# An opening by halves of tokens, and W21's product moved behind W11's, in a fused recurrent block on eight cores

## The chip, the cores and the metric

The kernel runs on the eight cores of one Trainium2 chip. Each core computes its own part and they don't exchange data; cores 0 to 3 are one die, 4 to 7 the other. The time is the device time of the slowest core in microseconds. Five engines work side by side on each core: TensorE (PE) multiplies matrices, VectorE (DVE), ScalarE (ACT) and GpSimd (POOL) do the rest, SyncE (SP) issues most DMAs. They meet at semaphores.

## The reference

```python
xn = layernorm(x)                          # (2, 16384, 1024), eps 1e-5
u = xn @ W_in.T + b_in
h_t = exp(lambda_log) * h_(t-1) + gamma * u_t   # along the sequence
s = h @ W_out.T + b_out + xn
g = silu((silu(xn @ wg.T) * (xn @ wu.T)) @ wd.T)   # wg, wu, wd: integers / 127, hidden size 3072
out = x + s * g
```

## The kernel before

A core owns 4096 tokens of one sequence and reads 256 tokens ahead of them to warm up the recurrence. It works through eight tiles (k = 1 to 8) of 512 tokens. A tile goes through the projection with W_in and the scan, then the gate and up products in 12 groups of 256 hidden columns (`group`), then the product with W_out, then the down stage with wd. Matmuls are in f16, sums in f32. From tile 2 on, each 2x2 product of blocks is done in Strassen-Winograd form, seven products rather than eight, with sums of weights and of activations made by the other engines.

**The order of the work** is written out by hand: each engine has one program, a list of instructions with waits on semaphores, and runs it strictly in order. A wait holds everything behind it on that engine. SP issues its DMAs in the same way, so a DMA can stand behind a wait that has nothing to do with it.

**The opening.** SP issues four loads of 128 rows of x (L1107), then the weights of group 0 (one load of 1 MB, L1110), of groups 1 to 3, and each further group when VectorE has used an older one. For each of the four row tiles VectorE makes the statistics (`bn`, L748; `aggr`, L759), ScalarE the square root (L566), VectorE the reciprocal and the scaled mean (`rstd`, L766 and L768), which it does for tile j-1 behind the statistics of tile j, and ScalarE the normalisation into xnb (`ln_apply`, L581). TensorE transposes each tile (L294) into four PSUM banks. When all four are done, ScalarE loads the table of Silu and copies out banks 0 and 2 (L589), VectorE banks 1 and 3 (L775), to xnbT. Then TensorE does group 0 as four products of eight matmuls of 512 tokens (`plain_group`, L366). GpSimd makes a difference of weights of each group (`weight_diff`, L1226), VectorE two sums (`weight_sums`, L804 and L806), ScalarE's queue stores them for the later tiles (L617). GpSimd's queue loads the warm tokens, b_out, W_in (behind its difference of group 4) and others. Ahead of group 7 TensorE transposes the warm tokens (L306), which ScalarE has normalised.

**The down stage** (`down`, tiles 2 to 8) is seven products in this order, named by Q: Q4 (banks 2 and 3), Q1 with W11 (banks 4 and 5), Q6 (banks 6 and 7), Q2 with W21 added into banks 4 and 5, Q7 (6 and 7), Q5 (0 and 1), Q3 with W22 added into 0 and 1. Each is 2 x 12 matmuls of 512 columns (L497). Four blocks of weights, T1 to T4, stay in wdfull. W11, W21 and W22 are loaded in each tile: W11 into wbuf[0], W21 into wbuf[1] (`stream_down`, L1124 and L1126), W22 over W21 (`stream_last`, L1131) when Q2 has ended. Between Q1 and Q2 ScalarE copies the banks of Q1 to pu (`down_copy`, L658), since U2 = Q1 + Q6 is needed apart. On ScalarE the copies stand behind the square root and the four normalisations of the next tile (L581). VectorE's order is h_sum 3, U2 (two adds), `residual` (four adds), then the subtraction for Q3 (L927) which waits for Q2, then the adds for Q7, Q5 and Q3, with the token sums of the next tile between them and `fourth_sum(k+1)` (L834), which waits for the next tile's first weights, between the last two adds.

SP's order in the down stage is: W11, W21, first piece of W_in (`stream_in`, L1118), four transposes of the next tile (L1101, each behind its normalisation), second piece of W_in (waits for Q1), the three loads for group 0 of the next tile (L1183, L1190, L1193), W22 (waits for Q2), third piece of W_in (waits for Q7), and the loads for group 1 (wait for Q3). The results go through ScalarE's Silu (L691) and GpSimd's `combine` (L1294, L1296), eight blocks a tile.

## Time and profile before

| | |
|---|---|
| time, median of 3 runs | 1159.59 us (1157.73 to 1163.81) |
| the profiled execution | 1165.65 us, span of its slowest core, core 4, 1164.1 us |
| spans of cores 0 to 7 | 1160.2, 1155.7, 1151.1, 1156.3, 1164.1, 1158.1, 1159.1, 1155.4 us |
| TensorE busy on core 4 | 1125.8 us, 97% of the span |
| VectorE, GpSimd, ScalarE busy | 67%, 58%, 31% |
| TensorE's first transpose, first matmul of group 0 | 10.97 us, 19.60 us |
| DMA, mean | 220 GB/s |

The profile is one execution. The span runs from the first to the last instruction of a core, and 1.5 us of the measured time lie around it. Times in it are in microseconds from the span's start unless another unit stands beside them. L386 is line 386 of the kernel. PE is TensorE's matmuls, PEld its loads of the stationary operand, SPq the queue of SyncE, POOLq that of GpSimd. A matmul of 512 columns is shown as 0.38 us, though the next begins 0.216 us after it: matmuls overlap.

### The profile page before, as it was taken

How to read it: one execution, taken by the hardware profiler on the slowest of the kernel's cores; microseconds unless marked ns; L12 is line 12 of the kernel's file. 1: busy time of each engine (PE TensorE's matmuls, PEld its weight loads, DVE VectorE, ACT ScalarE, POOL GpSimd, SP SyncE). 2: the span in 40 equal slices, each digit the busy share in tenths (PEclk: the TensorE clock that was granted, in tenths of full speed). 3: DMA queues.
4: the chain of work that ended last, by engine and by line, in shares of the span. 5: the costliest groups of instructions: out<-in, count | busy, mean ns of one | idle time of the engine just before them, and what ended most of it. 6: DMA issues, size and time to landing. Idle time of an engine off the chain costs nothing.

```text
span 1164.1 us, 23087 instructions; the slowest of 8 cores (1151.1 to 1164.1 us)
## 1 busy us (share of the span) xinstructions
PE 1125.8 (97%) x7544; PEld 736.9 (63%) x7544; DVE 778.5 (67%) x1030; ACT 365.2 (31%) x687; POOL 672.7 (58%) x588
## 2 busy tenths in 40 slices
PE   4999999899999999999999999999999999999997
PEld 2444445787458864688437884488744886468843
DVE  4463857788776676766757667766676667776663
ACT  4143032232333323333313333233233331433311
POOL 3261158785258844587364872758535875458736
PEclk9999999999999999999999999999999999999999
DMA  8999960998659868699567885667865776767723
GB/s 290 238 322 249 252 178 8 268 257 266 183 176 257 258 196 218 201 258 260 179 171 246 262 267 152 236 228 250 280 165 189 248 259 210 217 208 256 233 84 127
DMA packets 86934, 256.10 MB, mean 220 GB/s; under 512 B 36384, under 2 KB 36384, under 8 KB 81568
## 3 DMA queue, kind: packets, MB, share of 16 engines
q1 hardware_dynamic: 82128, 231.24, 64.5%
q0 software_dynamic: 2096, 13.89, 5.5%
q10 hardware_dynamic: 2592, 9.48, 2.1%
q8 instruction: 63, 1.03, 0.4%
q14 instruction: 55, 0.45, 0.1%
HBM read 223.39 MB, written 28.31 MB: 216 GB/s over the span
## 4 chain that ended last, share of the span: by engine, by line
PE 86%; DMA 7%; DVE 3%; issue 1%; ACT 1%; POOLq 1%; SPq 1%; DVEq 0%; ACTq 0%
PE pb L386 41%; PE pb L497 17%; PE pb L339 10%; PE pb L366 6%; PE pb L441 6%; DMA wbuf<-wd_t 5%; PE pb L477 4%; PE pb L431 2%; DMA wbuf<-sums 1%; DVE guT L782 1%; DMA xbuf<-xe 1%; DVE u L974 0%; POOLq L1295 0%; POOLq L1298 0%; ACT guT L600 0%
## 5 line engine op out<-in xcount | busy, mean ns | idle before, releaser
L386 PE MATMUL pb<-tsum,wbuf 128*128 128x256 f16 x2688 | 322.5, 273 | 1.5 <-DMA wbuf<-sums 1.5
L386 PEld LDWEIGHTS pb<-tsum,wbuf 128*128 128x128 f16 x2688 | 262.4, 98 | 34.8 <-issue 1.8
L386 PE MATMUL pb<-xnbT,wbuf 128*128 128x256 f16 x2016 | 248.9, 273 | 2.7 <-DVE u L974 1.1
L386 PEld LDWEIGHTS pb<-xnbT,wbuf 128*128 128x128 f16 x2016 | 196.3, 98 | 29.6 <-issue 5.2
L1294 POOL TENSOR_TENSOR c<-c,s_sb 128x512 bf16<-128x512 bf16 x64 | 92.6, 1447 | 167.9 <-ACT c L691 158.7
L1243 POOL TENSOR_TENSOR wbuf<-wbuf 128x1024 f16<-128x1024 f16 x77 | 163.8, 2128 | 5.7 <-DMA wbuf<-wgb_t 4.9
L1251 POOL TENSOR_TENSOR hbT<-c,silu 128x256 f16<-128x256 f32 x84 | 56.4, 672 | 162.9 <-ACT silu L625 162.9
L625 ACT ACTIVATE silu<-c 128x256 bf16<-128x256 f32 x252 | 104.5, 415 | 127.5 <-DVE c L974 123.8
L974 DVE SCALAR_TENSOR_TENSOR c<-pb,pu 128x512 f32<-128x512 f32 x168 | 116.2, 692 | 16.3 <-PE pb L386 14.4
L497 PE MATMUL pb<-wbuf,hbT 128*128 128x512 f16 x504 | 113.9, 383 | 9.2 <-DMA wbuf<-wd_t 9.2
L974 DVE SCALAR_TENSOR_TENSOR pu<-pb,pu 128x512 f32<-128x512 f32 x84 | 58.0, 690 | 87.5 <-ACT pu L631 81.5
L782 DVE TENSOR_TENSOR_SCAN guT<-lam_sb,carry,guT 128x512 bf16<-128x512 f32 x64 | 97.3, 1552 | 28.6 <-ACT guT L600 28.1
L625 ACT ACTIVATE silu<-pb 128x256 bf16<-128x256 f32 x84 | 32.3, 384 | 224.2 <-PE pb L386 205.4
L1296 POOL TENSOR_TENSOR xbuf<-xbuf,c 128x512 f32<-128x512 f32 x64 | 90.0, 1406 | 9.9 <-issue 1.0
L497 PEld LDWEIGHTS pb<-wbuf,hbT 128*128 128x128 f16 x504 | 49.4, 99 | 71.1 <-issue 13.9
L366 PE MATMUL pb<-xnbT,wdfull 128*128 128x512 f16 x384 | 87.3, 391 | 1.4 <-ACT xnbT L589 1.4
L339 PE MATMUL pb<-xnbT,hbT 128*128 128x512 f16 x384 | 83.9, 379 | 0.0
L497 PE MATMUL pb<-wdfull,hbT 128*128 128x512 f16 x336 | 74.8, 379 | 0.0
L974 DVE SCALAR_TENSOR_TENSOR c<-pb,u 128x512 f32<-128x512 f32 x84 | 58.1, 692 | 19.7 <-issue 16.4
L366 PEld LDWEIGHTS pb<-xnbT,wdfull 128*128 128x128 f16 x384 | 38.4, 100 | 49.5 <-issue 6.9
L974 DVE SCALAR_TENSOR_TENSOR u<-pb,pu 128x512 f32<-128x512 f32 x84 | 58.1, 692 | 14.7 <-issue 12.6
L600 ACT ACTIVATE guT<-pb,bgam_sb,gam_sb 128x512 bf16<-128x512 f32 x64 | 49.8, 777 | 57.0 <-PE pb L339 57.0
(119 smaller groups left out, 1336.4 us busy)
## 6 DMA issues: line engine op xcount, KB each, us to landing
wbuf<-sums SPq DMA_DIRECT2D x84, 768.0 KB, 5.4
wbuf<-wgb_t SPq DMA_DIRECT2D x84, 512.0 KB, 5.1
wbuf<-wd_t SPq DMA_DIRECT2D x21, 1536.0 KB, 10.7
wbuf<-wga_t SPq DMA_DIRECT2D x84, 256.0 KB, 4.6
out<-xbuf SPq DMA_DIRECT2D x31, 512.0 KB, 8.4
wdfull<-wgu_t SPq DMA_DIRECT2D x12, 1024.0 KB, 14.3
xbuf<-xe SPq DMA_DIRECT2D x6, 2048.0 KB, 12.4
sums<-wbuf ACTq DMA_DIRECT2D x12, 768.0 KB, 9.0
```

The lines of the kernel that those rows point to most:

```text
L339: ins = eng.matmul(pb[b0 + ec % 2][:, 0:tw], w[:, at + ec * 128:at + ec * 128 + 128], rhs, start=(kc == 0), stop=(kc == NK - 1))
L366: ins = eng.matmul(bank[i][:, :], w[:, col:col + 128], xnbT[:, kc * T:(kc + 1) * T], start=(kc == 0), stop=(kc == NK - 1))
L386: ins = eng.matmul(bank[:, half * 256:half * 256 + 256], w[:, half * 512 + kc * 128:half * 512 + kc * 128 + 128], rhs(kc), start=(first an ...
L441: ins = eng.matmul(bank[:, 0:512], a(c), b(c), start=(first and c == 0), stop=(c == 3), skip_group_check=True)
L497: ins = eng.matmul(pb[bank + m][:, 0:512], a(c, m), b(c), start=(first and c == 0), stop=(c == 11), skip_group_check=True)
L625: eng.activation(silu[:, col:col + 256], src[:, 0:256], AF.Silu, scale=scale).then_inc(s_a, 1)
L782: eng.tensor_tensor_scan(buf[:, ec * tw:(ec + 1) * tw], lam_sb[:, ec:ec + 1].broadcast_to([128, tw]), buf[:, ec * tw:(ec + 1) * tw], init, ...
L974: eng.scalar_tensor_tensor(dst[:, :], bank[:, :], HSC, u[:, :], ALU.mult, ALU.add).then_inc(s_d, 1)
L1243: eng.tensor_sub(slot(G, S4), slot(G, A12), slot(G, S2)).then_inc(s_s4, 1)
L1251: eng.tensor_mul(h4[:, i, 1, c + 1], c22[:, 256:512], silu[:, 768:1024]).then_inc(s_l, 1)
L1294: eng.tensor_mul(gslab[i % 4][:, 0:w], gslab[i % 4][:, 0:w], s_sb[:, blk])
L1296: eng.tensor_add(xbuf[p][:, blk], xbuf[p][:, blk], gslab[i % 4][:, 0:w]).then_inc(s_comb, 1)
```

## The change

The title names its two parts; other small edits go with them.

**The opening.** SP's loads are now two row tiles of x, ident, the first half of group 0's weights (A11 and A12, with a semaphore of their own), the other two row tiles, the other half of group 0's weights, then groups 1 to 3. The reciprocal and scaled mean of a row tile come right behind its statistics. TensorE transposes two row tiles, does the first 256 tokens of group 0's first two products, transposes the third, does the first 256 tokens of the other two products, transposes the fourth, and then does the second 256 tokens of all four. Group 0 so takes 64 matmuls of 256 tokens rather than 32 of 512. The copies from PSUM are made by halves too: ScalarE's first pair stands ahead of the third square root, VectorE's first pair behind the third tile's rstd. eps is set by GpSimd rather than loaded; ident is loaded by SP; ScalarE's four small loads come behind the opening.

**The down stage.** Q2 comes third and Q6 fourth. ScalarE's two copies stand behind the first and the second normalisation. VectorE's subtraction for Q3 comes ahead of the U2 adds. SP issues W22 ahead of the three loads for group 0 of the next tile.

```diff
...
 HSC = 2.0 ** -14
+EPS = 1e-5
...
 NTW = 3 + 12
-Q4, Q1, Q6, Q2, Q7, Q5, Q3 = range(7)
+Q4, Q1, Q2, Q6, Q7, Q5, Q3 = range(7)
...
 R_C22, R_C12, R_C21 = range(1, 4)
-E_U2, E_S4, E_U3A, E_C21A, E_U3B, E_C21B, E_C22A, E_C22B, E_C12A, E_C12B = 1, 3, 4, 5, 6, 7, 8, 9, 10, 11
+E_S4, E_U2, E_U3A, E_C21A, E_U3B, E_C21B, E_C22A, E_C22B, E_C12A, E_C12B = 1, 2, 4, 5, 6, 7, 8, 9, 10, 11
...
     ident_h = di("ident", [128, 128], F16)
-    eps_h = di("epsv", [128, 1])
...
     s_eps, s_id, s_set, s_bout = sem("s_eps"), sem("s_id"), sem("s_set"), sem("s_bout")
+    s_w0a = sem("s_w0a")
...
-    n_tr = lambda k, q: q + 1 if k == 1 else 5 + q
-    n_tev = lambda k, i: i + 1 if k == 1 else 3
+    n_tr = lambda k, q, h=1: 4 * h + q + 1 if k == 1 else 9 + q
+    n_tev = lambda k, i, h=1: 2 * h + i + 1 if k == 1 else 5
...
         return xbuf[k % 2][:, :].rearrange("p (j c) -> p j c", c=D)
+    def tr_dst(q, h):
+        return xnbT[:, q * D:(q + 1) * D].rearrange("p (c t) -> p c t", t=T)[:, :, h * 256:(h + 1) * 256]
+
+    def tr_src(q, h):
+        return pbh[4 + q][:, :].rearrange("p (c t) -> p c t", t=T)[:, :, h * 256:(h + 1) * 256]
...
     def tensor_prog(eng):
-        def transpose_first():
-            for j in range(4):
-                eng.wait_ge(s_ln, n_ln(1, j))
-                for kc in range(NK):
-                    ins = eng.transpose(
-                        pbh[4 + kc // 2][:, (kc % 2) * T + j * 128:(kc % 2) * T + (j + 1) * 128],
-                        xnb[:, j * D + kc * 128:j * D + (kc + 1) * 128],
-                        ident_sb[:, :])
-                    if j == 3 and kc % 2 == 1:
-                        ins.then_inc(s_tr, 1)
+        def transpose_first(j):
+            eng.wait_ge(s_ln, n_ln(1, j))
+            for kc in range(NK):
+                ins = eng.transpose(
+                    pbh[4 + kc // 2][:, (kc % 2) * T + j * 128:(kc % 2) * T + (j + 1) * 128],
+                    xnb[:, j * D + kc * 128:j * D + (kc + 1) * 128],
+                    ident_sb[:, :])
+                if j % 2 == 1 and kc % 2 == 1:
+                    ins.then_inc(s_tr, 1)
+
+        def first_half(i, h):
+
+            lo, hi = (F_A21, F_A22) if i >= 2 else (F_A11, F_A12)
+            for kc in range(NK):
+                if i == 0 and kc % 2 == 0:
+                    eng.wait_ge(s_tev_v if kc % 4 else s_tev_a, n_tev(1, kc // 4, h))
+                w = first(0, hi if kc >= 4 else lo)
+                col = (i % 2) * 512 + (kc % 4) * 128
+                ins = eng.matmul(
+                    pb[i][:, h * 256:(h + 1) * 256], w[:, col:col + 128],
+                    xnbT[:, kc * T + h * 256:kc * T + (h + 1) * 256],
+                    start=(h == 0 and kc == 0), stop=(kc == NK - 1),
+                    skip_group_check=True)
+            if h == 1:
+                ins.then_inc(s_p, 1)
+
+        def start_up():
+            eng.wait_ge(s_id, 16)
+            transpose_first(0)
+            transpose_first(1)
+            eng.wait_ge(s_w0a, 16)
+            first_half(0, 0)
+            first_half(1, 0)
+            transpose_first(2)
+            eng.wait_ge(s_w1[0], n_w1(0))
+            first_half(2, 0)
+            first_half(3, 0)
+            transpose_first(3)
+            for i in range(4):
+                first_half(i, 1)
...
                 for kc in range(NK):
-                    if g == 0 and i == 0 and kc % 2 == 0:
-                        eng.wait_ge(s_tev_v if kc % 4 else s_tev_a, n_tev(1, kc // 4))
...
                 product(m, 4, a11, stream(0), True)
-            eng.wait_ge(s_hs, n_hs(k, 2))
-            for m in range(2):
-                product(m, 6, s2, stay(T2), True)
...
                 product(m, 4, a12, stream(1), False)
+            eng.wait_ge(s_hs, n_hs(k, 2))
+            for m in range(2):
+                product(m, 6, s2, stay(T2), True)
...
                 product(m, 0, s4, stream(2), False)
-        eng.wait_ge(s_id, 16)
-        transpose_first()
+        start_up()
...
                     project_in(1)
-                plain_group(g)
+                if g:
+                    plain_group(g)
...
                 scale=rstd6[:, a:a + 1]).then_inc(s_ln, 1)
-        def tr_evict():
+        def tr_evict(h):
             for q in (0, 2):
-                eng.wait_ge(s_tr, n_tr(1, q))
-                eng.copy(xnbT[:, q * D:(q + 1) * D], pbh[q + 4][:, :]).then_inc(s_tev_a, 1)
+                eng.wait_ge(s_tr, n_tr(1, q, h))
+                eng.copy(tr_dst(q, h), tr_src(q, h)).then_inc(s_tev_a, 1)
...
                            scale=QINV * QINV / HSC).then_inc(s_dsilu, 1)
-        eng.dma_start(eps_sb[:, :], eps_h[:, :]).then_inc(s_eps, 16)
-        eng.dma_start(ident_sb[:, :], ident_h[:, :]).then_inc(s_id, 16)
+        eng.wait_ge(s_eps, 1)
+        eng.activation(dummy_sb[:, :], eps_sb[:, :], AF.Sqrt)
+        for h in range(2):
+            for j in (2 * h, 2 * h + 1):
+                sqrt(1, j, 1)
+                ln_apply(1, j)
+            tr_evict(h)
+        eng.activation(dummy_sb[:, :], eps_sb[:, :], AF.Silu)
...
             eng.dma_start(dst[:, :], src[:, :]).then_inc(s_set, 16)
-        eng.wait_ge(s_eps, 16)
-        eng.activation(dummy_sb[:, :], eps_sb[:, :], AF.Sqrt)
-        for j in range(4):
-            sqrt(1, j, 1)
-            ln_apply(1, j)
-        eng.activation(dummy_sb[:, :], eps_sb[:, :], AF.Silu)
-        tr_evict()
...
             eng.activation(dummy_sb[:, :], eps_sb[:, :], AF.Silu)
-            if k < NT:
-                for j in range(4):
+            for j in range(4):
+                if k < NT:
                     ln_apply(k + 1, j)
-            if k >= 2:
-                down_copy(k, 0)
-                down_copy(k, 1)
+                if k >= 2 and j < 2:
+                    down_copy(k, j)
...
                 rstd6[:, a:a + w], ALU.mult, ALU.mult).then_inc(s_rstd, 1)
-        def tr_evict():
+        def tr_evict(h):
             for q in (1, 3):
-                eng.wait_ge(s_tr, n_tr(1, q))
-                eng.tensor_copy(xnbT[:, q * D:(q + 1) * D], pbh[q + 4][:, :]).then_inc(s_tev_v, 1)
+                eng.wait_ge(s_tr, n_tr(1, q, h))
+                eng.tensor_copy(tr_dst(q, h), tr_src(q, h)).then_inc(s_tev_v, 1)
...
                 eng.wait_ge(s_st[g % 4], 16 * (g // 4))
+            if g == 0:
+                eng.wait_ge(s_w0a, 16)
...
                 out_weights()
+            eng.wait_ge(s_down, n_q(k, Q2, 1))
+            eng.drain()
+            eng.tensor_sub(h4[:, 1, 0], h4[:, 1, 0], hs2).then_inc(s_e, 1)
...
                 residual(k + 1)
-            eng.wait_ge(s_down, n_q(k, Q2, 1))
-            eng.drain()
-            eng.tensor_sub(h4[:, 1, 0], h4[:, 1, 0], hs2).then_inc(s_e, 1)
...
             aggr(1, j, 1)
-            if j:
-                rstd(1, j - 1, 1)
-        rstd(1, 3, 1)
-        tr_evict()
+            rstd(1, j, 1)
+            if j >= 2:
+                tr_evict(j - 2)
...
                 xnb[:, j * D:(j + 1) * D]).then_inc(s_xt, 16)
-        for j in range(4):
+        def load_rows(j):
...
             eng.dma_start(x_dst(k), x_src(k)).then_inc(s_x[k % 2], 16)
-        for g in range(LEAD):
+        load_rows(0)
+        load_rows(1)
+        eng.dma_start(ident_sb[:, :], ident_h[:, :]).then_inc(s_id, 16)
+        eng.dma_start(first(0, F_A11, 2), wgu_t[0:128, 0:2 * SLOT]).then_inc(s_w0a, 16)
+        load_rows(2)
+        load_rows(3)
+        eng.dma_start(first(0, F_A22, 2), wgu_t[0:128, 2 * SLOT:4 * SLOT]).then_inc(s_w1[0], 16)
+        for g in range(1, LEAD):
...
                 stream_in(k, 1)
+                stream_last(k - 1)
             if g == 1 and k >= 3:
-                stream_last(k - 1)
...
                 eng.wait_ge(s_st[g % 4], 16 * (g // 4))
+            if g == 0:
+                eng.wait_ge(s_w0a, 16)
...
             eng.drain()
+        eng.memset(eps_sb[:, :], EPS).then_inc(s_eps, 1)
...
         "ident": np.eye(128, dtype=np.float16),
-        "epsv": np.full((128, 1), 1e-5, dtype=np.float32),
...
```

## Rows read from the trace of the kernel before

**Rows 1.** The page's chain that ended last, core 4: shares of the span by engine.
```profile
PE 86%; DMA 7%; DVE 3%; issue 1%; ACT 1%; POOLq 1%; SPq 1%; DVEq 0%; ACTq 0%
```

**Rows 2.** Spans and granted clocks by core: us, mean share of full clock.
```profile
core 0: 1160.2 us, clock 0.994
...
core 4: 1164.1 us, clock 0.995
core 5: 1158.1 us, clock 0.997
```

**Rows 3.** TensorE's waits on cores 4, 0, 5: total us, times, longest.
```profile
PE pb L497 <- DMA wbuf<-wd_t: 9.2, 5, 2.7
...
PE pb L497 <- DMA wbuf<-wd_t: 5.4, 5, 2.2
...
PE pb L497 <- DMA wbuf<-wd_t: 5.0, 4, 2.2
```

**Rows 4.** Timeline, core 4, down stage of tile 3: start, us, what [idle before].
```profile
438.20 4.62 ACT L581 ACTIVATE xnb<-xbuf,negmr,rstd 128x1024 f16<-128x1024 f32 x4
...
439.73 5.34 PE L497 MATMUL pb<-wdfull,tsum 128*128 128x512 f16 x24
...
447.35 0.42 SPq L1193 DMA_DIRECT2D wbuf<-wgb_t  x1
...
450.33 0.33 SPq L1131 DMA_DIRECT2D wbuf<-wd_t  x1
...
452.22 2.54 DVE L927 TENSOR_TENSOR hbT<-hbT,tsum 128x3072 f16<-128x3072 f16 x1
...
462.96 5.34 PE L497 MATMUL pb<-wbuf,hbT 128*128 128x512 f16 x24 [2.35 <-DMA wbuf<-wd_t]
```

**Rows 5.** DMAs issued there (at 417, 447, 450): KB each, us to landing.
```profile
wbuf<-wd_t SPq DMA_DIRECT2D x1, 1536.0 KB, 9.0
...
wbuf<-wgb_t SPq DMA_DIRECT2D x1, 512.0 KB, 10.1
...
wbuf<-wd_t SPq DMA_DIRECT2D x1, 1536.0 KB, 12.4
```

**Rows 6.** Windows, cores 4, 4, 0: busy of PE, PEld, DVE, ACT, POOL; PEclk.
```profile
601.00:607.00 6.00, 5.34 (x17) 2.12 (x18) 0.80 (x2) 0.00 (x0) 5.25 (x5) 0.72 0.04 16
72.00:78.00 6.00, 5.00 (x28) 2.94 (x29) 3.27 (x5) 3.12 (x5) 2.69 (x4) 0.72 0.98 334
...
599.00:605.00 6.00, 4.49 (x13) 1.73 (x14) 0.68 (x2) 0.63 (x1) 4.93 (x5) 0.72 0.08 34
```

**Rows 7.** Timeline, core 4, group 0's matmuls, then its weight loads.
```profile
19.60 25.67 PE L366 MATMUL pb<-xnbT,wdfull 128*128 128x512 f16 x105 [1.40 <-ACT xnbT L589]
...
25.10 0.15 PEld L366 LDWEIGHTS pb<-xnbT,wdfull 128*128 128x128 f16 x1 [0.28 <-issue]
25.47 4.42 PEld L366 LDWEIGHTS pb<-xnbT,wdfull 128*128 128x128 f16 x21 [0.22 <-issue]
```

**Rows 8.** Timeline, core 0, the end of the opening.
```profile
15.90 2.11 POOL L1226 TENSOR_TENSOR wbuf<-wdfull 128x1024 f16<-128x1024 f16 x1 [15.20 <-DMA wdfull<-wgu_t]
...
16.44 1.58 DVE L768 SCALAR_TENSOR_TENSOR negmr<-mv,rstd 128x1 f32<-128x1 f32 x1
...
21.98 2.29 PE L366 MATMUL pb<-xnbT,wdfull 128*128 128x512 f16 x5 [1.40 <-ACT xnbT L589]
```

**Rows 9.** Timeline, core 4, ahead of the warm transposes.
```profile
60.66 2.10 DVE L804 TENSOR_TENSOR wbuf<-wdfull 128x1024 f16<-128x1024 f16 x1
...
73.00 1.72 PE L306 MATMUL pb<-ident_sb,xbuf 128*128 128x128 f16 x16 [2.04 <-ACT xbuf L581]
```

**Rows 10.** Core 5, timeline of POOL, DMA issued at 43.7, timeline of PE.
```profile
42.93 0.57 POOL L1308 DMA_DIRECT2D winT<-win_t  x1
...
wdfull<-wgu_t SPq DMA_DIRECT2D x1, 1024.0 KB, 23.6
...
67.41 7.07 PE L366 MATMUL pb<-xnbT,wdfull 128*128 128x512 f16 x32 [0.33 <-DMA wdfull<-wgu_t]
```

## The prediction

> **What bounds the kernel now.** I read the page first: TensorE is busy 97% of the span (the table above), and the chain that ended last is TensorE for 86% of it [rows 1]. So a gain can only come from stretches where TensorE waits or runs at its lower clock. The chain's largest foreign part is DMA, 7%, and the list of TensorE's waits puts names to it: the fourth piece of the down weights, W22 (wbuf<-wd_t), on every core [rows 3]. Next I read the timeline of one down stage [rows 4] and the opening [rows 7, 8], then other cores, because the measured time is that of the slowest core and the cores differ (1151.1 to 1164.1 us; three are shown) [rows 2].
>
> The down stage is seven products of 24 matmuls, 5.18 us each. W22 goes over W21's buffer, so its DMA is issued when W21's product, the fourth, has ended (450.33), and lands 12.4 us later [rows 4, 5]; only the two products behind it, 10.4 us, lie beside it. TensorE then sits idle 2.35 us ahead of the last product [rows 4].
>
> **Part 1: the down stage.** W21's product becomes the third. W22's trigger moves from 450.3 to about 445.3. It also moves ahead of the three loads of the next tile's first weights in SP's queue. Those were issued just ahead of it at 446.45 to 447.7 and landed at 457.5 (447.35 + 10.1) [rows 4, 5]; W22 landed 5.2 us after them. So W22 should land about 5 us after the piece of W_in that stays ahead of it, near 457, against 460.9 where the last product wants to start. Bounds: if loads behind it share the bandwidth to the end, it lands where all of them land together, 462.7; issued 3 to 5 us earlier with the same 12.4 us it lands at 457.7 to 459.7. I take "landed in time" in all five tiles that wait now (tiles 3 to 7; tile 8 has no such loads and no wait). Gain: the whole wait, 9.2 us on core 4, 5.4 on core 0, 5.0 on core 5 [rows 3].
>
> Waits also cost clock. Behind the longest one on core 4 the granted clock is 0.72 in a stretch of 6 us, the same on core 0 [rows 6]: 0.28 x 6 = 1.7 us lost. Core 5 has no such dip. Gain 1.7 on cores 0 and 4.
>
> What takes the wait's place: W21's product accumulates into the banks of W11's, so it needs ScalarE's copies of them. Those stood behind four normalisations (438.20, 4.62 us) and were not late, as another product lay between. Now the product would start at 439.73. The first copy comes behind the first normalisation: 438.20 + 1.16 + 0.57 + 0.15 to release = 440.1. That is 0.3 us lost per tile, five tiles: +1.5. Bounds 0 (the copy in time) and 1.2 (one more normalisation ahead of it) per tile. The second copy ends at about 441.8, TensorE wants it at 442.7. Tile 2's normalisations begin just as its second product does, and tile 8 has none, so nothing is lost there. W21's DMA goes out at 417.5 and takes 9.0 us [rows 5]: landed 13 us ahead of its new use, nothing.
>
> Behind the copies stand the later normalisations, 1.1 us later, then SP's four transposes, the load of W_in's second piece, and W22 itself, which is issued near 447 rather than 445.3; that is in the estimate. On VectorE the subtraction for the last product (2.5 us, at 452.22) [rows 4] now stands ahead of the two U2 adds, waits for W21's product until 445.3 and is done by 448; the adds follow at 448 and 450.6, each over 1.5 us before TensorE needs it, and the rest of its work ends no later than before. GpSimd's tail at tile 8 hangs on the fifth product, whose place is the same: no gain or loss.
>
> **Part 2: the opening.** Before, on core 4, TensorE starts on group 0 at 19.60 [rows 7], after four row tiles have been normalised one after another, transposed, and copied out. The weight loads show its clock: one every 0.43 us to 25.1, then 21 in 4.42 us, 0.21 each [rows 7]; that is 1.2, then 2.4 GHz. So the first 14 matmuls take 5.9 us and the other 18 take 3.9: group 1 begins at about 29.3. On core 0 it is worse: GpSimd's 2.11 us subtraction starts at 15.90 and VectorE's small negmr at 16.44 takes 1.58 us rather than 0.16 [rows 8]; group 0 starts at 21.98 [rows 8], and group 1, with 12 matmuls at the low pace, at 31.2.
>
> After: reciprocal and scale follow each tile's statistics at once, so the first normalisation starts at 8.3 and the second at 10.8. Half 0 is transposed by 13.1. ScalarE copies its two pieces to about 13.9 and only then takes the square root of tile 2; VectorE's two pieces stand behind that one's reciprocal and end near 15.4. So TensorE runs densely from about 15.1: 16 matmuls of 256 tokens at 0.213 (3.4 us), to 18.1; eight transposes, to 19.0; 16 more, part at the low clock, to 21.4 if the clock rises about 5 us after 15.1 (it took 5.9 in the old opening). Tile 3's rows come 2 us later than before (half a megabyte of weights goes ahead), its normalisation ends at 19.8, so its transposes are not late: 21.4 to 22.3. First copy out, 22.5; then 32 matmuls at 0.108, 3.5 us. Group 1 begins at 26.0: 3.3 less 0.3 for the waits between copies, **-3.0 on core 4**. On cores where GpSimd held VectorE the same sum gives 26.3 against 31.2, **-4.9** (core 0); about -4.4 on core 5, whose rows of x land 1.5 us later. Group 0's matmuls are twice as many and half as wide; at 0.108 each against 0.216 that costs nothing.
>
> Four small DMAs and a table load now stand ahead of ScalarE's first silu, which goes to about 26.7; its store goes out near 28, as before on core 4. Nobody needs group 0's banks before 33. The eps and ident DMAs are worth nothing: their users were waiting for x.
>
> Downstream, core 4 has a wait of 2.04 us before the warm transposes at 73.0, on ScalarE, that cores 0 and 5 don't have [rows 9], and a dip of the same size behind it, 0.72 in 72 to 78 [rows 6]. It comes from GpSimd's subtraction, which starts at 60.09 and falls on VectorE's sums: 2.10 us for one at 60.66 [rows 9] that takes 0.68 elsewhere, and as much more for the next. With TensorE and VectorE 3 us ahead, VectorE is past it: another -3.7 on core 4, if so. But weights may become late. On core 5 the load for group 6 took 23.6 us to land and TensorE already waited 0.33 us for it; W_in's load was issued at 42.93, 0.8 us ahead of it [rows 10]. That load now goes out 4 us earlier, mostly ahead of W_in's, which follows a store that moves by 1.5 us only. So group 6 is served, and group 7, whose load landed 2.2 us early on core 5, may cost 0.5: -3.9 on core 5.
>
> **The sum**, on the profiled execution (span + 1.5 = 1165.65):
> core 4: 1164.1 - 9.2 - 1.7 + 1.5 - 3.0 - 3.7 = 1148.0.
> core 0: 1160.2 - 5.4 - 1.7 + 1.5 - 4.9 = 1149.7.
> core 5: 1158.1 - 5.0 + 1.5 - 3.9 = 1150.7.
> The slowest is 1150.7, with 1.5 around it 1152.2. That is 13 below this execution, which held core 4's bad luck; the median of three, 1159.6, should fall by what an ordinary core loses, 7.4 (core 5) or somewhat more: 1150 to 1152. I say **1152.0**. A difference below 0.5% (5.8 us) is about what a measurement can't tell from none, so "faster" begins at 1153.8.
>
> **Rivals.**
> *The opening gives little* (0.24). Two ways to one result. One: the clock does not rise in the chopped opening. Before, the transposes stood in four bursts of 1 us from 10.97 on, and it was low at 19.6 all the same; if it rises only 5.9 us after half 1 begins at about 23.4, half 1 takes 6.4 us and group 1 begins at 29.8: +0.5 on core 4, -1.5 on the others. Against it: the two dense runs, 3.4 us each, are parted by less than 1 us. The other: DMA, near full through the opening, lands group 6's and 7's weights no earlier, so core 5 gains nothing before 75 us, however early it starts. Then core 5 ends at 1154.6, perhaps a dip more: 1156.
> The Trainium skill, in "TensorE: Matmul & The Clock Gate", section on PE-mode transposes, says that a transpose doesn't count as busy time of TensorE in the way a matmul does, and the full clock doesn't engage on it. By that rule the first way is the likelier; core 4's old opening agrees, but it can't tell transposes from pauses.
>
> *W22 isn't in time or the copies cost more* (0.08). If W22 shares with the loads behind it and lands at 462.7, or the copies cost 1.2 a tile, half or more of part 1 is gone: core 5 at 1158.1 - 2.5 + 1.5 - 3.9 = 1153.2, and 1154.7 with what lies around it.
>
> *Slower than before* (0.04). The next tile's first loads stand behind W22 now. VectorE's fourth_sum waits for them between the last two adds of the stage; the last silu and the scaling of the projection follow, and TensorE's third column block waits for that. I expect the landing at 462 to 464. It may come up to 466.4 before anything moves; from there TensorE loses each us in five tiles, and a wait of 2 us brings the 1.7 of a dip. At 471 it is (4.6 + 1.7) x 5 = 31 us: about 1175. Half a percent slower needs 469.
>
> *The change doesn't reach the slowest core*: it does, all cores wait for W22 (0.4 to 9.2 us); no chance of its own.
>
> **How the numbers follow.** Forecast 0.64 (1148.5 to 1155); opening gives little 0.24 (1154 to 1157.5); part 1 half lost 0.08 (1153 to 1156); slower 0.04. The range that leaves out 2 in 10 or less, with the copies' and the clock's bounds in: 1148.5 to 1157.0. Faster: 0.56 of the forecast, 0.05 of the first rival, 0.04 of the second, 0.65; slower 0.04; same 0.31.
>
> **What would show it.** In the profile after: TensorE's wait on wbuf<-wd_t gone from the list and a wait of about 0.3 us on ScalarE's pu ahead of the third product; W22 issued near 447 and landed by 459; products without a gap up to the projection. Group 1 beginning at 26 to 28 on all cores, first weight load at 0.11 us spacing near 20. No wait on wdfull<-wgu_t over 1 us near 60 and 70, none on wbuf<-wgb_t or on ScalarE's guT in the projection. I'd be wrong if the clock stays low past 24, if ScalarE's copy is over a microsecond late, or if the slowest core after has a new wait I haven't named.

## The result, and the profile after

The kernel after takes **1153.77 us** (median of ten runs, 1152.57 to 1155.38), the kernel before, timed beside it, 1159.11 us: ratio **0.9955, interval 0.9942 to 0.9968**. That is 5.3 us or 0.45% faster, just inside the 0.5% below which I had said that a difference can't be told from none; the interval ends below 1. The forecast was 1152.0. In some executions the cores of a die or of both run at a lower granted clock, and the time is some per cent longer: every median and ratio here leaves those out.

The profiled run of after took 1153.38 us. The spans by core, answering to [rows 2]:

```profile
core 0: 1151.8 us, clock 0.996
...
core 4: 1149.8 us, clock 0.996
```

The slowest core is now core 0. In the page's chain that ended last, DMA has fallen from 7% [rows 1] to 1%, and VectorE and ScalarE have come up:

```profile
PE 87%; DVE 5%; ACT 3%; DMA 1%; issue 1%; DVEq 1%; POOLq 1%; SPq 0%; POOL 0%; ACTq 0%
```

TensorE's waits on core 4 after (us in total, times, longest), where [rows 3] had 9.2 us for W22:

```profile
PE pb L300 <- ACT xnb L616: 10.1, 2, 8.8
PE pb L421 <- DVE u L1009: 3.4, 3, 3.1
PE pb L421 <- DMA wbuf<-wga_t: 3.2, 1, 3.2
PE pb L315 <- DVE xnbT L808: 1.0, 1, 1.0
PE pb L532 <- ACT pu L693: 0.9, 4, 0.4
```

W22 (wbuf<-wd_t) is gone from this list, here and on every core. In its place stand the first copy (L693, 0.9 us), as forecast, and a wait that I had not named: 3.4 us for u, VectorE's first sum in tile 2. The one for wga (the gate weights of a group, 3.2 us) was 0.7 us before.

**The down stage.** Timeline of core 4, tile 3, the stage of [rows 4]; it now begins at 424.8. First the engines, then SyncE's queue:

```profile
433.83 1.23 ACT L616 ACTIVATE xnb<-xbuf,negmr,rstd 128x1024 f16<-128x1024 f32 x1
434.96 0.56 ACT L693 COPY pu<-pb 128x512 f32<-128x512 f32 x1
435.67 5.34 PE L532 MATMUL pb<-wbuf,hbT 128*128 128x512 f16 x24 [0.15 <-ACT pu L693]
456.39 5.34 PE L532 MATMUL pb<-wbuf,hbT 128*128 128x512 f16 x24
```

```profile
441.78 0.38 SPq L1166 DMA_DIRECT2D wbuf<-wd_t  x1
442.25 0.38 SPq L1225 DMA_DIRECT2D wbuf<-wga_t  x1
```

The third product starts 10.86 us behind the first, where 10.36 would be no wait at all; 0.2 of that comes back, as the product behind it follows after 5.00 us. W22 is issued 17.0 us behind the stage's start and lands 11.7 us later, at 28.7 of the stage; the last product (456.39, 31.4 of the stage) doesn't wait. I counted the same in tiles 3 to 6 of all cores: a stage of 36.57 us against 36.26 without waits, and 36.85 in tile 7.

**The opening.** Core 4, where [rows 7] had group 0 at 19.60; PE first, then the weight loads:

```profile
8.75 1.01 PE L300 MATMUL pb<-ident_sb,xnb 128*128 128x128 f16 x8 [8.75 <-ACT xnb L616]
13.89 3.14 PE L315 MATMUL pb<-xnbT,wdfull 128*128 128x256 f16 x14 [0.96 <-DVE xnbT L808]
20.22 3.71 PE L315 MATMUL pb<-xnbT,wdfull 128*128 128x256 f16 x32 [0.49 <-ACT xnbT L624]
23.76 8.58 PE L401 MATMUL pb<-xnbT,wdfull 128*128 128x512 f16 x39
```

```profile
13.86 2.69 PEld L315 LDWEIGHTS pb<-xnbT,wdfull 128*128 128x128 f16 x14 [1.41 <-issue]
17.32 1.68 PEld L315 LDWEIGHTS pb<-xnbT,wdfull 128*128 128x128 f16 x16
```

Group 1 (L401) begins at 23.76; I had said 26.0. The pace of the loads is 0.19 us at 13.9 and 0.105 at 17.3: the step from 1.2 to 2.4 GHz, with eight transposes between the two rows. Core 4 is the earliest: the granted clock becomes full at 17.0 here, and at 19.0 to 21.8 on the others.

**Where it went.** The mean over the eight cores of the times at which a stage begins (us; each is the first weight load of that stage on a core's timeline), for all kernels of this study but those of experiments 4 and 5:

```
                          group 1   tile 2's     2nd down   last down    end
                                    1st group    stage      stage
before, first profile       31.0      199.0       292.4      1113.6     1157.5
before, second profile      30.2      197.5       289.8      1107.2     1151.1
down stage alone            30.4      197.6       291.0      1107.8     1151.7
opening alone               25.6      192.8       288.2      1105.9     1149.8
after                       25.6      193.1       288.1      1105.1     1149.0
whole transposes            29.0      196.3       290.4      1107.4     1151.4
b_out later                 25.4      192.8       287.2      1104.2     1148.1
 and stores earlier         25.8      193.4       282.7      1099.8     1143.7
 and copies first           25.6      193.3       282.6      1097.8     1141.7
 stores earlier, old down   26.1      194.2       283.4      1103.1     1147.0
eps, ident by ScalarE       26.2      194.3       289.7      1106.7     1150.6
```

Three things are to be seen. The three profiles with the old opening start group 1 at 30.5 in the mean, after and the opening alone at 25.6: 4.9 us, and all of it is still there at tile 2's first group (198.0 against 193.0). In tile 2 some 2 us of it are lost again (291.1 against 288.2 at the second down stage). And the two profiles of the kernel before differ by 6 us among themselves, most of it in the down stages.

**Tile 2's start** is where it is lost. Core 0 of after, timelines of TensorE, VectorE and GpSimd, then VectorE's scans and GpSimd's last combination before the change, and the clock behind the wait (a row of the windows: us, busy of PE, PEld, DVE, ACT, POOL, then the granted clock, DMA share, GB/s):

```profile
200.42 1.86 PE L421 MATMUL pb<-xnbT,wbuf 128*128 128x256 f16 x8 [4.09 <-DVE u L1009]
```

```profile
181.30 16.15 DVE L815 TENSOR_TENSOR_SCAN guT<-lam_sb,carry,guT 128x512 bf16<-128x512 f32 x8 [2.48 <-ACT guT L635]
197.55 0.88 DVE L829 CAST carry<-guT 128x8 f32<-128x8 bf16 x1
```

```profile
180.06 2.12 POOL L1261 TENSOR_TENSOR xnb<-xnb,boutb 128x1024 f16<-128x1024 f16 x1 [0.22 <-issue]
...
196.52 1.88 POOL L1340 TENSOR_TENSOR xbuf<-xbuf,c 128x512 f32<-128x512 f32 x1
```

```profile
187.57 14.25 DVE L782 TENSOR_TENSOR_SCAN guT<-lam_sb,carry,guT 128x512 bf16<-128x512 f32 x8 [6.46 <-ACT guT L600]
...
196.50 1.89 POOL L1296 TENSOR_TENSOR xbuf<-xbuf,c 128x512 f32<-128x512 f32 x1
```

```profile
198.00:204.00 6.00, 3.58 (x21) 2.66 (x22) 3.72 (x7) 0.83 (x2) 4.76 (x5) 0.72 0.16 64
```

TensorE's first sums wait 4.09 us for VectorE, which is still in its eight scans, two us each, while GpSimd works off the first tile's combinations (L1340) and the additions of b_out (L1261) up to 198.4. Behind the wait the granted clock is 0.72 over 6 us: 1.7 us more. Before, the same wait was 1.0 us on core 0 and 0.8 to 1.8 on the others (0.8 to 2.3 in the second profile). TensorE had come 6.7 us earlier on core 0. VectorE started its scans 6.3 us earlier and ended them 4.4 us earlier: they took 16.2 us instead of 14.3, and the small copy behind them 0.88 instead of 0.17. GpSimd's last combination had not moved. In the mean of the cores TensorE is 5.9 us earlier here than in the first profile, GpSimd's last combination 2.3; cores 0 and 3, where it moved least (0 and 0.5), have the longest waits.

### The profile page after: what moved, and what is told of

Same layout as the page of the kernel before. It is cut to its first block, busy times and chain, and to the rows that moved or that the text cites. A ratio compares the mean times of both kernels' runs of the same rounds, so it can differ in the third digit from the quotient of the medians.

```text
span 1151.8 us, 23167 instructions; the slowest of 8 cores (1146.4 to 1151.8 us)
## 1 busy us (share of the span) xinstructions
PE 1122.4 (97%) x7576; PEld 739.6 (64%) x7576; DVE 773.0 (67%) x1032; ACT 365.2 (32%) x689; POOL 679.8 (59%) x589
## 4 chain that ended last, share of the span: by engine, by line
PE 87%; DVE 5%; ACT 3%; DMA 1%; issue 1%; DVEq 1%; POOLq 1%; SPq 0%; POOL 0%; ACTq 0%
PE pb L421 40%; PE pb L532 17%; PE pb L376 10%; PE pb L401 7%; PE pb L476 6%; PE pb L512 4%; PE pb L466 2%; DVE stats L781 2%; DMA wbuf<-sums 1%; DVE guT L815 1%; PE pb L315 1%; ACT xnb L616 1%; ACT L601 1%; DVE u L1009 1%; POOLq L1339 0%
## 5 line engine op out<-in xcount | busy, mean ns | idle before, releaser
L815 DVE TENSOR_TENSOR_SCAN guT<-lam_sb,carry,guT 128x512 bf16<-128x512 f32 x64 | 103.2, 1649 | 20.6 <-ACT guT L635 20.5
L1340 POOL TENSOR_TENSOR xbuf<-xbuf,c 128x512 f32<-128x512 f32 x64 | 97.7, 1526 | 10.2 <-issue 1.4
L401 PE MATMUL pb<-xnbT,wdfull 128*128 128x512 f16 x352 | 76.5, 379 | 0.0
L376 PEld LDWEIGHTS pb<-xnbT,hbT 128*128 128x128 bf16 x384 | 37.5, 98 | 45.4
```

The lines of the kernel that those rows point to most:

```text
L376: ins = eng.matmul(pb[b0 + ec % 2][:, 0:tw], w[:, at + ec * 128:at + ec * 128 + 128], rhs, start=(kc == 0), stop=(kc == NK - 1))
L401: ins = eng.matmul(bank[i][:, :], w[:, col:col + 128], xnbT[:, kc * T:(kc + 1) * T], start=(kc == 0), stop=(kc == NK - 1))
L815: eng.tensor_tensor_scan(buf[:, ec * tw:(ec + 1) * tw], lam_sb[:, ec:ec + 1].broadcast_to([128, tw]), buf[:, ec * tw:(ec + 1) * tw], init, ...
L1340: eng.tensor_add(xbuf[p][:, blk], xbuf[p][:, blk], gslab[i % 4][:, 0:w]).then_inc(s_comb, 1)
```

## The experiments

**1. The down stage alone.** The kernel before with this part of the change, ScalarE's copies and VectorE's subtraction included:

```diff
-Q4, Q1, Q6, Q2, Q7, Q5, Q3 = range(7)
+Q4, Q1, Q2, Q6, Q7, Q5, Q3 = range(7)
...
+                stream_last(k - 1)
             if g == 1 and k >= 3:
-                stream_last(k - 1)
```

> The kernel before with the edits of the down stage alone (the order of the products, the copies between the normalisations, W22's load ahead of the slots' loads); its opening is untouched. Theory: the two parts of the change add up, and the down stages gave the smaller half. In the profiles the mean start of the second down stage came 4.3 us earlier and that of the last one 8.5 us earlier, so the down stages hold 4.2 of 8.5, and by the medians (1159.1 to 1153.8) about half of 5.3: 1156.5 (1155.5 to 1157.5). No core waits for W22 in tiles 3 to 7; each of these stages takes 36.57 us from its first product to the next tile's loads; group 1 begins at about 31 us as before. Rival: the gain of the down stages comes in part from where the earlier start of tile 2 has shifted the cores against each other (which changes how the loads of two cores collide); then this kernel keeps waits of 1 us and more for W22 on some cores and stays within 1 us of 1159.1.

Measured: 1155.24 us, ratio 0.9969 (0.9957 to 0.9981), so 3.6 us; the median lies 0.3 us below the theory's bracket. No core waits for W22; core 4's list has the copy instead:

```profile
PE pb L497 <- ACT pu L658: 0.6, 4, 0.2
```

The second and the last down stage are 816.8 us apart (mean of the cores), as in after (817.1).

**2. The opening alone.** The kernel after with the old down stage.

```diff
-Q4, Q1, Q2, Q6, Q7, Q5, Q3 = range(7)
+Q4, Q1, Q6, Q2, Q7, Q5, Q3 = range(7)
```

> The kernel after with the down stage of before put back: only the opening is changed. Theory: group 1 begins at 23.7 to 27 us, tile 2's first group waits for VectorE's u as in the kernel after (3 to 4 us on cores 0, 3 and 4, with a dip of the clock behind it), so of 5.5 us gained 4 are left at the second down stage; W22's waits of 5 to 9 us on cores 0, 4 and 5 are back. Time 1155.5 to 1157.0, the rest of the gain. Rival: the opening's gain is worth nothing at the end, because the cores that gain most wait longer for W22: 1158.5 or more.

Measured in four runs: 1155.45 to 1160.70 us; ratio 0.9981 (0.9960 to 1.0002), so 2.2 us, and no gain isn't excluded. Its trace has the wait for u on all cores (1.7 to 3.3 us) and the start of tile 2 5 us early, as expected. Not as expected: the waits for W22 are 0.4 to 2.1 us, and none on three cores, though the down stage is that of the kernel before. The two parts add up (3.6 + 2.2 against 5.3), but what W22 costs is not one number.

**3. The kernel before, profiled again.** No edit.

> The kernel before once more, for a second profile of it. Its first profiled run (1165.65 us) lay 6 us above the median of its runs. Theory: the waits for W22 differ from run to run, and were larger than usual in that run: now they are half or less (9.2 us on core 4, 5.4 on core 0 and 5.0 on core 5 then; in the kernel with the changed opening alone, whose down stage is the same, 2.0 us at most), the second and the last down stage are 816 to 818 us apart in the mean of the cores instead of 821.2, and the time is 1157 to 1160. Rival: the waits are a fixed property of the kernel before, of 5 to 9 us on cores 0, 4 and 5, and the 6 us lie elsewhere (outside the spans or in the opening).

Measured: 1156.55 us, slightly below the bracket. TensorE's waits for W22 on core 3, the worst with core 5, and core 0:

```profile
PE pb L497 <- DMA wbuf<-wd_t: 1.7, 3, 0.7
...
PE pb L497 <- DMA wbuf<-wd_t: 0.8, 2, 0.5
```

Cores 4 and 5 had 0.4 and 1.7. Cores 1 and 2 had 1.0 and 0.9, which the lists put to VectorE (`DVE c`): its add had been done for 1.9 us, while W22 landed 0.25 us before the product began, as ahead of every product that waited for it. The sum over the cores is 6.5 us against 38.8 in the first profile, and the two down stages are 817.4 apart instead of 821.2. So [rows 3] were the rows of an unlucky run.

This profile also has a wait that the first one doesn't: in tile 3 of cores 0, 3, 4 and 7 the last product waits 1.2 to 1.5 us for VectorE's add into u (L914), which here does end last. Experiment 11 comes back to it.

**4. W22 behind the next tile's loads.** After, with W22's load back in its old place in SyncE's queue:

```diff
-                stream_last(k - 1)
             if g == 1 and k >= 3:
+                stream_last(k - 1)
```

> The kernel after, only W22's load is put back behind the three loads of the first slots on SyncE. It is released by the same product and issued some 1 to 3 us later. Theory A (place in the queue matters): on cores 0, 3, 4 and 7, where the third of these loads lands 31.9 to 33.2 us behind the stage's first product in the kernel after, W22 now lands there, and its product, due at 31.4, waits 0.5 to 2 us in each of tiles 3 to 7; on cores 1, 2, 5 and 6 it lands at 30 to 31.3 and nothing waits. Together 3 to 8 us more than the kernel after on the slow cores, so 1156 to 1159. Theory B (only the earlier trigger matters): no wait for W22, time within 0.5 us of the kernel after (1153.8).

In this profile the granted clock is 0.81 on all cores from about 215 to 371 us, in tile 2 and nowhere else, so its 1184 us say nothing, and only tiles 3 to 7 are read. There W22 is late on all eight cores; on cores 3 and 7:

```profile
PE pb L532 <- DMA wbuf<-wd_t: 3.0, 3, 1.5
...
PE pb L532 <- DMA wbuf<-wd_t: 3.7, 2, 2.2
```

From the third down stage to the last it is 684.1 us in the mean and 687.8 on the worst core, against 681.2 on the cores of after. The worst cores were 7, 3, 5 and 0 (6.6, 4.7, 4.4 and 3.3 us more than in after), not 0, 3, 4 and 7, but the size is theory A's: the earlier trigger alone does not do it. The same stages took 685.3, 681.5, 681.8 and 683.8 us in the four profiles with the whole old down stage (before twice, experiments 2 and 11), so in this profile the trigger alone gives no net gain, and none of the eight profiles that have the new place too has a wait for W22. One profile of waits that differ so much from run to run doesn't give the size.

**5. The copies behind all four normalisations.**

```diff
             for j in range(4):
                 if k < NT:
                     ln_apply(k + 1, j)
-                if k >= 2 and j < 2:
-                    down_copy(k, j)
+            if k >= 2:
+                down_copy(k, 0)
+                down_copy(k, 1)
```

> The kernel after, with ScalarE's two copies of the first banks behind all four normalisations, as the kernel before has them, but with W21's product still in third place. Theory: the product in third place, due 10.4 us behind the stage's first, waits until the four normalisations are done (13.7 us in the kernel before) and the first copy (0.5 us), so 3.5 to 4 us in each of tiles 3 to 7 on every core: 17 to 20 us more than the kernel after, 1171 to 1174, and up to 8 more if the clock falls behind each wait. Rival: the normalisations begin early enough that the copies are only 1 us late: 1158 to 1160.

Measured in one run: 1180.75 us, 27 more than after. Core 0, tile 3: ScalarE's and TensorE's timelines and the windows:

```profile
433.60 4.62 ACT L616 ACTIVATE xnb<-xbuf,negmr,rstd 128x1024 f16<-128x1024 f32 x4
438.13 1.05 ACT L693 COPY pu<-pb 128x512 f32<-128x512 f32 x2
```

```profile
438.84 7.03 PE L532 MATMUL pb<-wbuf,hbT 128*128 128x512 f16 x24 [3.54 <-ACT pu L693]
```

```profile
438.00:442.00 4.00, 3.16 (x11) 1.23 (x12) 0.00 (x0) 1.17 (x3) 0.00 (x0) 0.75 1.09 196
442.00:446.00 4.00, 4.00 (x17) 1.75 (x16) 0.00 (x0) 0.60 (x1) 1.92 (x2) 0.83 0.50 183
```

The wait is 3.5 us; the product behind it then takes 7.03 us instead of 5.34, at a granted clock of 0.75 to 0.83. So on cores 0 and 3 a stage grows by 4.8 to 6.1 us (41.4 to 42.8 against 36.57 and 36.85): this order of ScalarE's work is what makes W21's product possible in third place, and the clock adds half as much again to the wait. Not always: in one stage each of cores 2, 5 and 7 no dip follows, and the stage takes 39.97 us.

**6. The halves undone.** All transposes and copies ahead of group 0's first product; loads, epsilon and normalisations as in after:

```diff
             transpose_first(1)
+            transpose_first(2)
+            transpose_first(3)
             eng.wait_ge(s_w0a, 16)
             first_half(0, 0)
```

> The kernel after, with the halves undone on TensorE: all four blocks of rows are transposed and their eight pieces copied out before the first product of group 0; loads, epsilon and the order of the normalisations stay as in the kernel after. Theory: the halves carry most of the opening's gain. The fourth transpose ends at about 20 us, the first copies 1 us later, and the 64 half-width products (0.11 us each at the full clock, 0.21 at half) then take 7 to 11 us, the slower as the clock has to rise only now: group 1 begins at 28.5 to 31 us, 3 to 5 us later than in the kernel after. Rival: the loads' new order and the early normalisations carry it (they already put the fourth transpose at 19 to 20 us), and group 1 begins at 26.5 to 28 us.

Measured: group 1 at 29.0 in the mean, 3.4 us behind after (25.6) and 1.5 ahead of the old opening (30.5). The halves carry two thirds, the normalisation that no longer waits for the next block's statistics and the earlier rows one third. Core 4:

```profile
20.26 9.12 PE L315 MATMUL pb<-xnbT,wdfull 128*128 128x256 f16 x64 [0.18 <-ACT xnbT L624]
29.22 2.10 PE L401 MATMUL pb<-xnbT,wdfull 128*128 128x512 f16 x9
```

The 64 products take 9.12 us. The last weight load at the slow pace starts at 24.1 here and at 16.2 in after (23.6 and 19.0 in the mean of the cores; 26.4 and 25.2 in the two profiles of before). So the halves gain twice: products start 6 us earlier, and those at 1.2 GHz lie where TensorE would have stood idle for the third and fourth block.

**7. Epsilon and identity loaded by ScalarE again.**

```diff
-        eng.wait_ge(s_eps, 1)
+        eng.dma_start(eps_sb[:, :], eps_h[:, :]).then_inc(s_eps, 16)
+        eng.dma_start(ident_sb[:, :], ident_h[:, :]).then_inc(s_id, 16)
+        eng.wait_ge(s_eps, 16)
```

> The kernel after, with ScalarE issuing the loads of epsilon and of the identity at its start as before (the memset of epsilon and the identity's load between the rows' loads are taken back). Theory: the first rows' statistics, which began at 4.7 us on cores 0, 3, 4 and 6 against 5.65 in the kernel before, start about 1 us later again, and group 1 with them: 26 to 27 us as the mean of the cores instead of 25.6. Rival: the loads from ScalarE cost the rows nothing; the first statistics stay at 4.7 us and only ScalarE's table and first normalisation wait, or nothing moves (group 1 at 25.6 in the mean).

Measured: the first statistics begin at 6.25 us in the mean of the cores, against 5.48 in after and 6.44 and 6.37 in the two profiles of before; group 1 begins at 26.2 against 25.6. The theory's sign and nearly its size (0.8 and 0.6 us). The cores of one profile differ by 1.9 us in the statistics, but their mean is 5.39 to 5.54 in all nine other profiles with the new opening's loads, so that delay stands out. The 0.6 us at group 1 don't: the eight of them with the halves in place have 25.4 to 26.1, so that this arrives at group 1 is likely, not shown.

**8. b_out added later.** What TensorE waits for at tile 2's start:

```diff
                 combine(k, b)
-                if k == 1 and i < 4:
-                    residual(2, i)
...
+                    if k == 2 and g >= 8:
+                        residual(2, g - 8)
```

> The kernel after, with GpSimd's four additions of b_out to the second tile's rows moved from between the first tile's combinations to behind the last four groups of tile 2. Theory: what VectorE's u is late for at tile 2's start (4.3 us on core 0, 3.9 on core 3, 3.4 on core 4, with a dip of the clock behind it) is that GpSimd still runs the first tile's combinations, to 198.4 us on core 0, beside VectorE's scans, which take 1.98 us each instead of some 1.3. GpSimd sat 4.95 us for the transposes' landing ahead of the first of these additions, and the four take 2.1, 2.3, 5.0 and 2.1 us. Without them the combinations end some 16 us earlier, at 182; the scans take 1.3 us, the wait for u is 1 us or less on each core, no dip follows, and the time is 1.5 to 2.5 us less than that of the kernel after: 1151.3 to 1152.3. Rival A: the scans are late by themselves or by ScalarE; then the wait for u stays at 3 to 4 us and the time at 1153.8. Rival B: GpSimd, busy 17.2 of 20 us at 240 to 260, is late with the four additions behind the last groups; then a new wait of TensorE for GpSimd's or VectorE's results of 2 us or more near 280 to 300 gives the gain back.

Measured: 1153.24 us, ratio 0.9953 (0.9937 to 0.9969); after has 0.9955. The cause is right: the wait for u falls to 0.4 to 0.5 us at its longest on every core and the dip behind it is gone. The time is not. Core 4's waits:

```profile
PE pb L421 <- DMA wbuf<-wga_t: 3.0, 1, 3.0
...
PE pb L421 <- DVE u L1009: 0.5, 1, 0.5
```

TensorE now waits for the third group's weights (wga_t), 1.1 to 3.0 us on all cores (0.3 to 3.2 in after, behind the wait for u), with a dip on six of them between 212 and 221. Only 1 us of the 2 to 3 lost in tile 2 has come back by the second down stage. Neither of my rivals named this.

**9. And the first tile's stores earlier.** SyncE's queue of core 0 in the kernel of experiment 8 shows the reason: the four stores, 512 KB each, stand between the second and the third group's loads:

```profile
200.80 3.60 SPq L1172 DMA_DIRECT2D out<-xbuf  x4
204.49 1.04 SPq L1225 DMA_DIRECT2D wbuf<-wga_t  x1
```

The rows to be stored had been ready since 183, and the DMA engines had idled from 160 to 195 (share 0.01 or less). One line moves them:

```diff
-            if g == (3 if k == 2 else 2):
+            if g == 2:
```

> The kernel with the later additions of b_out, and SyncE's four stores of the first tile's rows moved ahead of the loads of tile 2's third group instead of its fourth. Theory: the later additions took TensorE's wait for u away (0.5 us is left on every core), but the time hardly fell, as TensorE now waits 1.1 to 3.0 us for wga of the third group at about 210, with a dip of the clock behind it: SyncE holds the four stores, 2 MB, back until 200.8 us, where they run beside that group's loads, while the DMA engines are idle from 160 to 195 and GpSimd's combinations end at 183. Stored at 183, they are out of the way: no wait for wga over 1 us, no dip at 210 to 218, and of the 94.4 us from tile 2's first group to its down stage 2.5 to 4 go: 1149.5 to 1151.0. Rival A: the loads are slow by the neighbour core's or their own amount (three loads a group); then the wait for wga or sums stays at 2 us and more and the time at 1153. Rival B: the wait for the stores' combinations now holds the third group's loads back, and a longer wait stands in its place: 1154 or more.

Measured: **1148.56 us, ratio 0.9918 (0.9902 to 0.9933)**, 9.5 us faster than before, and 1 us better than I expected. No wait for wga or sums of 0.4 us or more, no dip between tile 2's start and the end of its groups on any core. SyncE's queue again:

```profile
177.19 9.69 SPq L1172 DMA_DIRECT2D out<-xbuf  x4
197.89 0.34 SPq L1225 DMA_DIRECT2D wbuf<-wga_t  x1
```

From tile 2's first group to its down stage it is now 89.3 us, where before, after and the kernels of experiments 1 to 3 had 92.3 to 95.4. The loads of wga on core 0 say why (KB each, median us to landing), first in after, issued from 204 to 212, then here, from 197 to 212 (10.8 us in the kernel of experiment 8):

```profile
wbuf<-wga_t SPq DMA_DIRECT2D x2, 256.0 KB, 12.3
```

```profile
wbuf<-wga_t SPq DMA_DIRECT2D x3, 256.0 KB, 3.5
```

**10. And each copy ahead of its normalisation.**

```diff
             for j in range(4):
+                if k >= 2 and j < 2:
+                    down_copy(k, j)
                 if k < NT:
                     ln_apply(k + 1, j)
-                if k >= 2 and j < 2:
-                    down_copy(k, j)
```

> The kernel with the stores earlier, and in the down stage each of ScalarE's two copies ahead of the normalisation that it stood behind. Theory: the first bank is complete 7.8 us behind the stage's first product and ScalarE is free for it at 9.0; the copy then ends at 9.6, before its product is due at 10.36, and the second ends near 11.2, due at 12.95. The 0.3 us (0.6 in tile 7) that TensorE waits for the first copy in the kernel after vanish: a stage takes 36.26 us instead of 36.57 and 36.85, which is 1.8 us over tiles 3 to 7 on every core: 1.5 to 2.0 us less than the kernel with the stores earlier. Rival: the transposes of the next tile start 0.6 us later and what follows them on SyncE with them, so a wait for W22 or for the next tile's rows comes back: no gain.

Measured: **1145.01 us, ratio 0.9887 (0.9872 to 0.9902)**: 13.1 us faster than before, the best kernel here. Core 0, tile 3, which starts at 417.48:

```profile
426.31 0.57 ACT L693 COPY pu<-pb 128x512 f32<-128x512 f32 x1
426.77 1.24 ACT L616 ACTIVATE xnb<-xbuf,negmr,rstd 128x1024 f16<-128x1024 f32 x1
428.20 0.58 ACT L693 COPY pu<-pb 128x512 f32<-128x512 f32 x1 [0.19 <-PE pb L532]
```

```profile
422.66 10.52 PE L532 MATMUL pb<-wbuf,hbT 128*128 128x512 f16 x48
```

The copy ends at 426.9, the second and third product run as one block of 48 matmuls, and the copies are out of every core's list of waits. From the third to the last down stage it is 679.4 us instead of 681.2: 1.8, as expected. (The medians differ by 3.5; these two kernels' intervals touch, so I take the 1.8 of the traces.)

**11. The old down stage with the stores earlier.** VectorE's subtraction is back behind the additions of b_out too.

```diff
-Q4, Q1, Q2, Q6, Q7, Q5, Q3 = range(7)
+Q4, Q1, Q6, Q2, Q7, Q5, Q3 = range(7)
```

> The kernel with the stores earlier, with the down stage of the kernel before put back (order of the products, copies behind the normalisations, W22's load behind the slots' loads). It tells what the down part is worth where the cores run closer together. Theory: the waits for W22 differ from run to run (9.2 us in all on the worst core in the first profile of before, 1.7 in the second, 2.0 with the changed opening alone), against a steady 1.5 to 1.8 us for the copies in the new down stage. In a profile the stages from the second to the last are 815.5 to 818 us apart in the mean of the cores (817.1 with the new down stage), and by the medians the old down stage costs 1 to 3 us, as the slowest core is the one that waited most: 1149.5 to 1151.5 against 1148.6. Rival: with the openings early on all cores the old down stage costs nothing: 1148.6 or less. Other rival: it costs what the terms of the first profile say, 5 us and more: above 1153.5.

Measured: 1150.49 us, ratio 0.9933 (0.9918 to 0.9949), 1.7 us by the ratios behind experiment 9; the intervals overlap. Seven of its cores wait for W22, cores 4 and 7 with a dip behind it; core 7:

```profile
PE pb L532 <- DMA wbuf<-wd_t: 2.9, 2, 2.7
```

The down stages from the second to the last are 819.6 us apart, more than my 815.5 to 818. Not all of it is W22. In tile 7 every core waits 1.0 to 1.5 us for VectorE's add into u, 10.7 us in sum beside 14.0 for W22 (which alone would have held these eight products by 0 to 1.3 us); core 4, its list and VectorE's timeline ahead of that wait:

```profile
PE pb L532 <- DVE u L950: 1.5, 1, 1.5
```

```profile
986.26 5.53 DVE L864 TENSOR_TENSOR xnb<-xnb,boutb 128x1024 f16<-128x1024 f16 x4 [3.54 <-DMA xnbT<-xnb]
...
991.88 1.76 DVE L963 TENSOR_TENSOR hbT<-hbT,tsum 128x3072 f16<-128x3072 f16 x1
```

VectorE waits there for the next tile's transposed rows, adds b_out, and only then makes the subtraction; its later adds end 1.5 us too late. In experiment 2 the same wait is on five cores in tile 7, in experiment 3 on four in tile 3, and none of the nine profiles with the new order has it. So the new down stage cures two waits. That it is the earlier subtraction that cures the second fits these rows; no run changes it alone.

Three profiles with this down stage beside the first give 817.4, 817.7 and 819.6, against 816.8 to 817.1 with the new order: the mean core gains 0.3 to 3, the worst core more, and the measured time is the worst core's.

## Why the prediction was right in part and wrong in part

**The down stage, mechanism:** right for W22 and for the copies. W22's wait is gone on every core; it is issued 17.0 us behind the stage's start (I had 447 against 429.16, so 17.8) and lands at 28.7 (27.8). The next tile's loads behind it land by 33.3, before the 37.2 from which anything would move, so the rival "slower" had no case; nor did "W22 isn't in time". The copies cost 0.31 us in four tiles and 0.59 in the fifth, 1.8 in all for my 1.5. Put at nothing was VectorE's new order ("the rest of its work ends no later than before"): the first profile showed no wait for its adds, but experiments 2, 3 and 11 have one of 1.0 to 1.5 us, once, on four to eight cores, and it is gone with the new order.

**The down stage, size:** the term "the whole wait, 9.2 us on core 4, 5.4 on core 0, 5.0 on core 5" came from one profiled execution, and a second has 0.4, 0.8 and 1.7. I knew that this execution lay 6 us above the median and left core 4 out for it, which was right: core 5's net, -5.0 + 1.5 = -3.5, is close to what the down stage alone measured (3.6). That is in part luck: the 5.0 is one draw, and VectorE's wait isn't in it. The worst core of an ordinary run is simply whichever waited most; in the comparison of experiments 9 and 11 the part is worth 1.7, both waits together.

**The opening, size at group 1:** too small. I had -3.0, -4.9 and -4.4 us on cores 4, 0 and 5; between the first profiles it was -5.4, -6.6 and -6.0, and -4.9 between the means of the three profiles with the old opening and the two with the new. Two steps were mis-sized. The first normalisation starts at 7.4 on core 4, not 8.3: the rows' statistics begin a microsecond earlier. I had called the DMAs of eps and ident "worth nothing"; experiment 7 gives them 0.8 us of that. And on core 4 the clock rose at 17.0, where I had 20.1; the mean of the cores is 19.7, near my figure. The rival that it would not rise in the chopped opening fell: on no core of after does a load at the slow pace start later than 21.5.

By the Trainium skill's rule in "TensorE: Matmul & The Clock Gate", section on PE-mode transposes, the transposes don't count as TensorE's busy time as matmuls do. These runs neither confirm nor refute that. From the first product to the full granted clock it is 6.6 us in the mean of the cores in after, where a pause of 1.0 to 2.5 us and bursts of eight transposes lie between, 3.3 us with all transposes ahead (experiment 6) and 5.0 and 4.4 in the two profiles of before: the chopped opening does hold the clock back, but pauses and transposes can't be told apart. It begins 8 to 9 us earlier than the old one, and that decides. The rival's sum, group 1 at 29.8, was off by 6 us on core 4.

**The opening, what is left of it:** the step that failed. I carried -3.0, -4.9 and -4.4 to the end of the kernel and only asked about the warm transposes and the weights of groups 6 and 7. Tile 2's start I never looked at, though the change moves TensorE more than the others there: GpSimd's additions of b_out wait for the second tile's transposed rows (xnbT), and its combinations end at 198.4 on core 0 as before. VectorE started earlier, had all its scans beside them, and so ended less early than TensorE. TensorE ran into 1.1 to 4.1 us of waiting for u and a dip on five cores. Experiment 8 shows that cause; experiment 9 shows the one queued behind it, stores that collide with the loads. That one is older than the change: in the first profile of before all cores wait 1.5 to 3.2 us for loaded sums of weights near 220 us, seven of them with a dip there. Together they hid more than the change had lost: with both away the opening's gain stays, and 3.5 us come on top (282.7 against 291.1 at the second down stage).

**The 3.7 us of the warm transposes on core 4:** gone there, but what I argued for it ("VectorE is past it") isn't shown. The same wait, on ScalarE's xbuf, is 1.9 us on core 7 of after and up to 2.7 on single cores of the later kernels. In the first profile of before it fell on cores 4 and 7, in the second on none: a draw, too. The wait for group 6's or 7's weights (0.5 on core 5) was 1.3 on core 3 and absent elsewhere.

**The sum.** Profile against profile it was nearly exact, and by luck (1165.65 to 1153.38; I had 1152.2), but with an opening that was worth more at its place and less at the end, and with a down stage that was measured in an unlucky run. Median against median I had 7.6 and got 5.3: two errors of opposite sign that didn't quite cancel. "Within 0.5%" had 0.31 from me; it should have had as much as "faster", once the spread of core 4's waits was taken seriously.

## What to carry to other kernels

When one engine gains time, follow the others to the next place where they meet, and ask what each of them has queued there: here two lines (an addition that could wait, stores that could go first) were worth as much as the change. Waits for DMA on eight cores are a draw, not a property: two profiles of one kernel had 38.8 and 6.5 us of them; take the term from more than one, or give the range both. A copy that a product needs goes in front of the work that merely fills ScalarE's time. And where a product waits for several things, compare when each of them was done: a list of waits names the one that came last, needed or not.
